# First batch of a fused pre-norm attention and FFN kernel: its normalisation and weight preparation dealt out anew over the engines

### Which function is being tuned?

```python
def _layernorm(x, axis=-1, eps=1e-05):
    m = jnp.mean(x, axis=axis, keepdims=True)
    v = jnp.var(x, axis=axis, keepdims=True)
    return (x - m) / jnp.sqrt(v + eps)
# attention, 16 heads of 16 channels, on layernorm(x)
w = (x @ W_qkv.T).reshape(B, N, h, d).transpose(0, 2, 1, 3)
norm = jnp.sqrt(jnp.sum(w * w, axis=-2, keepdims=True))
w_normed = w / jnp.maximum(norm, 1e-12)
logits = jnp.sum(w_normed * w_normed, axis=-1) * temp[None, :, :]
Pi = jax.nn.softmax(logits, axis=1)
Pi_n = Pi / (jnp.sum(Pi, axis=-1, keepdims=True) + 1e-08)
dots = jnp.einsum('bhn,bhnd->bhd', Pi_n, w * w)[:, :, None, :]
out = -(w * Pi[..., None]) * (1.0 / (1.0 + dots))
x = x + out.transpose(0, 2, 1, 3).reshape(B, N, D) @ W_out.T + b_out
# feed-forward, on layernorm(x)
result = jnp.einsum('bsd,od->bso', x, weight)
pooled = x.reshape(*x.shape[:-1], x.shape[-1] // r, r).sum(axis=-2)   # r = 64
x = x + result + pooled @ disha
```

### Which lines change?

In the prologue alone: DVE, not POOL, works out the variances of batch 0 (four small operations a half, the q weight's centring between them), POOL keeps only the power; ACT sums the rows of the q weight, after an early activation that has its table loaded; of each half of batch 0, ACT normalises two tiles and DVE two; PE turns 44 dummy transposes at its start and 10 more ahead of the first tokens; the loads of the other two weights are issued by the sync engine; and folding, transposing and splitting these weights comes later on DVE, PE and ACT, behind the projection of batch 0. The loop is untouched. The diff, without semaphore and buffer declarations (`FIRST_ACT`, `WARM` and `WARM_AGAIN` are constants):

```diff
     assert CH == 2 and GROUPS == 4 and PAIRS == 4 and HALF == 512 and D == 256
     RING = 4
+    FIRST_ACT = 2
+    WARM, WARM_AGAIN = 44, 10
     FIRST, LAST = -2, B + 2
     LOOP = (2, 2 + (B - 2 - 2) // RING * RING)
...
                             sp.wait_ge(x_loaded[b - 1], 16)
                         sp.dma_start(x_tok[:, (s + 2) % RING], x_dram[b]).then_inc(x_loaded[(s + 2) % RING], 16)
                         if isinstance(b, int) and b == 1:
+                            sp.wait_ge(first_loaded, 16)
+                            sp.dma_start(raw_f[:], ffn_weight.rearrange("(c p) d -> p c d", p=P)).then_inc(f_loaded, 16)
+                            sp.dma_start(raw_o[:], w_out.rearrange("(c p) d -> p c d", p=P)).then_inc(o_loaded, 16)
                             small_loads()
                 if there(i - 2):
                     b = i - 2
...
                                         ALU.pow).then_inc(rstd_ready, 1)
-            pool.wait_ge(first_stats_ready, 1)
-            half_rstd(0, 0, ln1_stats, ln1, first_chain, first_rstd, slice(0, HT))
+            def first_power(h, ready):
+
+                ts = slice(h * HT, (h + 1) * HT)
+                pool.wait_ge(first_var, h + 1)
+                nc.gpsimd.tensor_tensor(ln1["rstd"][:, 0, ts], ln1["var"][:, 0, ts], neg_half[:, ts],
+                                        ALU.pow).then_inc(ready, 1)
+
+            first_power(0, first_rstd)
+            first_power(1, rstd1_ready)
             def step(i, s):
...
             def first_steps():
-                half_rstd(0, 0, ln1_stats, ln1, ln1_chain, rstd1_ready, slice(HT, TILES))
+                pool.sem_inc(ln1_chain, 5)
                 pool.wait_ge(stats1_ready, 2)
                 half_rstd(1, 1, ln1_stats, ln1, ln1_chain, rstd1_ready)
                 pool.wait_ge(xn_ready, 2)
...
                 pool.wait_ge(xn_ready, 6)
                 add_bias(2)
-            pool.wait_ge(stats1_ready, 1)
             first_steps()
             run_steps(pool, step, 2)
...
         def _(act):
             act.dma_start(raw_q[:], w_qkv.rearrange("(c p) d -> p c d", p=P)).then_inc(q_loaded, 16)
             act.dma_start(raw_d[:], disha).then_inc(d_loaded, 16)
-            act.wait_ge(first_loaded, 16)
-            act.dma_start(raw_f[:], ffn_weight.rearrange("(c p) d -> p c d", p=P)).then_inc(f_loaded, 16)
-            act.dma_start(raw_o[:], w_out.rearrange("(c p) d -> p c d", p=P)).then_inc(o_loaded, 16)
+
+            def sum_rows(c):
+
+                nc.scalar.activation(z_scaled[:, c], raw_q[:, c], ACT.Copy, scale=-1.0 / D,
+                                     accum_out=q_negmean[:, c:c + 1]).then_inc(q_summed, 1)
+
+            act.wait_ge(const_chain, 4)
+            nc.scalar.activation(table_probe[:], ones[:, 0:1], ACT.Copy)
+            act.wait_ge(q_loaded, 16)
+            for c in range(CH):
+                sum_rows(c)
             def weight_hi(n, dst, src, scale=1.0):
                 act.wait_ge(wt_staged, n + 1)
...
             def normalise(b, q, slot, h):
                 reach(act, xt_staged, 2 * (b - 1) + h + 1)
-                if isinstance(b, int) and b == 0 and h == 0:
-                    act.wait_ge(first_rstd, 1)
-                elif h == 0 or (isinstance(b, int) and b == 0):
+                if h == 0:
                     reach(act, rstd1_ready, b + 1)
                 for t in range(h * HT, (h + 1) * HT):
                     ins = nc.scalar.activation(xn[:, t], x_tok[:, slot, t], ACT.Copy,
...
                 nc.scalar.activation(expd, shifted[:], ACT.Exp).then_inc(exp_ready, 1)
+            act.wait_ge(first_rstd, 1)
+            for t in range(FIRST_ACT):
+                ins = nc.scalar.activation(xn[:, t], x_tok[:, 0, t], ACT.Copy, scale=ln1["rstd"][:, 0, t:t + 1])
+            ins.then_inc(xn_ready, 1)
             weight_hi(0, wq_hi[:], acc[:, 0], 2.0)
-            normalise(0, 0, 0, 0)
-            normalise(0, 0, 0, 1)
             staged_hi(xt_staged, 1, half(xt_hi, 0), xt_hi_ready)
+            act.wait_ge(rstd1_ready, 1)
+            for t in range(HT, HT + FIRST_ACT):
+                ins = nc.scalar.activation(xn[:, t], x_tok[:, 0, t], ACT.Copy, scale=ln1["rstd"][:, 0, t:t + 1])
+            ins.then_inc(xn_ready, 1)
             staged_hi(xt_staged, 2, half(xt_hi, 1), xt_hi_ready)
             for g in range(GROUPS):
                 save_w(0, 0, g)
+            staged_hi(xt_staged, 3, half(xt_hi, 0), xt_hi_ready)
+            save_rows(0)
             weight_hi(1, wf_hi[:], spread[:, 0:512], 2.0)
             weight_hi(2, wo_hi[:], spread[:, 512:1024])
-            staged_hi(xt_staged, 3, half(xt_hi, 0), xt_hi_ready)
-            save_rows(0)
             act.wait_ge(xn_ready, 3)
             normalise(1, 1, 1, 1)
...
                 if t == TILES - 1:
                     ins.then_inc(stats1_ready, 1)
                 elif t == HT - 1 and isinstance(b, int) and b == 0:
-                    ins.then_inc(first_stats_ready, 1)
+                    ins.then_inc(first_chain, 1)
             def coefficient_step(b, q, n):
...
                         second_stats(i - 1, (s - 1) % 2, 2 * k)
                         second_stats(i - 1, (s - 1) % 2, 2 * k + 1)
+            def first_half_var(h, between):
+
+                ts = slice(h * HT, (h + 1) * HT)
+                nc.vector.tensor_tensor(ln1["diff"][:, 0, ts], ln1_stats[:, 0, ts, 1], ln1_stats[:, 0, ts, 4],
+                                        ALU.subtract).then_inc(first_chain, 1)
+                nc.vector.scalar_tensor_tensor(out=ln1["m2"][:, 0, ts], in0=ln1_stats[:, 0, ts, 2], scalar=D * LN_EPS,
+                                               in1=ln1_stats[:, 0, ts, 5], op0=ALU.add,
+                                               op1=ALU.add).then_inc(first_chain, 1)
+                between(0)
+                dve.wait_ge(first_chain, 3 * h + 3)
+                nc.vector.tensor_tensor(ln1["sq"][:, 0, ts], ln1["diff"][:, 0, ts], ln1["diff"][:, 0, ts],
+                                        ALU.mult).then_inc(first_chain, 1)
+                between(1)
+                dve.wait_ge(first_chain, 3 * h + 4)
+                nc.vector.scalar_tensor_tensor(out=ln1["var"][:, 0, ts], in0=ln1["m2"][:, 0, ts], scalar=4.0 / D,
+                                               in1=ln1["sq"][:, 0, ts], op0=ALU.mult,
+                                               op1=ALU.add).then_inc(first_var, 1)
+
+            def first_normalise(h):
+
+                dve.wait_ge((first_rstd, rstd1_ready)[h], 1)
+                for t in range(h * HT + FIRST_ACT, (h + 1) * HT):
+                    ins = nc.vector.tensor_scalar(xn[:, t], x_tok[:, 0, t], ln1["rstd"][:, 0, t:t + 1], None, ALU.mult)
+                ins.then_inc(first_xn, 1)
+
+            def centre_q(c):
+
+                dve.wait_ge(q_summed, c + 1)
+                nc.vector.tensor_scalar(raw_q[:, c], raw_q[:, c], q_negmean[:, c:c + 1], None,
+                                        ALU.add).then_inc(q_centred, 1)
+
             for t in range(HT):
                 first_stats(0, 0, t)
-            dve.wait_ge(q_loaded, 16)
-            centre_rows(raw_q, q_mean, q_negmean, q_chain, 0, q_centred)
+            dve.wait_ge(first_chain, 1)
+            first_half_var(0, centre_q)
+            first_normalise(0)
             for t in range(HT, TILES):
                 first_stats(0, 0, t)
+            dve.wait_ge(stats1_ready, 1)
+            first_half_var(1, lambda n: None)
             weight_lo(0, wq_lo[:], wq_hi[:], acc[:, 0], 2.0)
-            for t in range(HT):
+            staged_lo(xt_hi_ready, 1, half(xt_lo, 0), half(xt_hi, 0), xt_lo_ready)
+            first_normalise(1)
+            for t in range(TILES):
                 first_stats(1, 1, t)
-            staged_lo(xt_hi_ready, 1, half(xt_lo, 0), half(xt_hi, 0), xt_lo_ready)
-            for t in range(HT, TILES):
-                first_stats(1, 1, t)
-            fold_weights()
             staged_lo(xt_hi_ready, 2, half(xt_lo, 1), half(xt_hi, 1), xt_lo_ready)
             dve.wait_ge(xt_staged, 1)
             dve.wait_ge(rstd1_ready, 2)
...
                 ins = nc.vector.tensor_scalar(xn[:, t], x_tok[:, 1, t], ln1["rstd"][:, 1, t:t + 1], None, ALU.mult)
             ins.then_inc(xn_ready, 1)
             mask_temp()
+            fold_weights()
             for n in range(4):
                 coefficient_step(0, 0, n)
+            staged_lo(xt_hi_ready, 3, half(xt_lo, 0), half(xt_hi, 0), xt_lo_ready)
             weight_lo(1, wf_lo[:], wf_hi[:], spread[:, 0:512], 2.0)
             weight_lo(2, wo_lo[:], wo_hi[:], spread[:, 512:1024])
-            for t in range(HT):
-                first_stats(2, 2, t)
-            staged_lo(xt_hi_ready, 3, half(xt_lo, 0), half(xt_hi, 0), xt_lo_ready)
-            for t in range(HT, TILES):
+            for t in range(TILES):
                 first_stats(2, 2, t)
             softmax(0, 0)
```

(17 more changed lines are left out.)

### Where does the old version spend its time?

The page is one execution under the profiler, slowest core; times in us unless marked ns, Lnnn a source line. Parts: engine busy times, 40 slices in busy tenths (PEclk is TensorE's granted clock), DMA queues, the critical chain, the costliest instruction groups (busy, mean ns, idle before and its releaser), DMA issues.

```text
span 418.2 us, 9066 instructions
## 1 busy us (share of the span) xinstructions
PE 390.1 (93%) x3022; PEld 356.3 (85%) x3022; DVE 343.2 (82%) x878; ACT 305.3 (73%) x600; POOL 305.7 (73%) x314
## 2 busy tenths in 40 slices
PE   0787799999999999999999999999999999999886
PEld 0565689989898999989998998989898998988785
DVE  3679998988888898888888898888889886886865
ACT  1488698696887868696987869697887869575430
POOL 3307599789697878879697878969787878864542
PEclk9999999999999999999999999999999999999999
DMA  7600020503205050401305050310405020202022
GB/s 247 227 23 2 0 102 2 201 2 115 89 2 202 2 201 0 169 31 75 125 0 201 0 201 0 129 72 33 168 0 201 0 103 2 100 2 100 2 103 100
DMA packets 6230, 34.82 MB, mean 83 GB/s; under 512 B 896, under 2 KB 1856, under 8 KB 2368
## 3 DMA queue, kind: packets, MB, share of 16 engines
q1 hardware_dynamic: 5312, 33.69, 21.6%
q10 hardware_dynamic: 896, 0.85, 0.7%
HBM read 17.76 MB, written 16.78 MB: 83 GB/s over the span
## 4 chain that ended last, share of the span: by engine, by line
PE 88%; DVE 7%; ACT 2%; DMA 1%; issue 1%; DVEq 0%; ACTq 0%; SPq 0%
PE acc L936 43%; PE acc L925 20%; PE stage L887 13%; PE spread L887 7%; PE logit L973 4%; DMA x_tok<-in_L_attn_x_dram 1%; DVE ln_stats L612 1%; DVE u_ch L699 1%; DVE w_sq L672 1%; PE logit L887 1%; DVE u_lo L705 1%; DVE x1t_lo L564 1%; DVE xt_lo L564 1%; ACT u_hi L435 0%; PE logit L989 0%
## 5 line engine op out<-in xcount | busy, mean ns | idle before, releaser
L323 POOL TENSOR_TENSOR x<-x,z_scaled 128x512 f32<-128x512 f32 x60 | 77.9, 1313 | 15.7 <-ACT z_scaled L445 15.6
L310 POOL TENSOR_TENSOR u_lo<-u_ch,u_hi 128x1024 fp32r<-128x1024 f32 x29 | 69.7, 2404 | 15.0 <-ACT u_hi L435 14.4
L315 POOL TENSOR_TENSOR x_tok<-x_tok,bias 128x2048 f32<-128x2048 f32 x16 | 73.8, 4614 | 0.0
L417 ACT ACTIVATE x1t_hi<-stage 128x1024 fp32r<-128x1024 f32 x31 | 31.9, 1028 | 43.5 <-PE stage L887 43.5
L466 ACT ACTIVATE xn<-x_tok,ln_rstd 128x256 f32<-128x256 f32 x124 | 53.0, 508 | 5.8 <-POOL ln_rstd L341 5.8
L936 PE MATMUL acc<-wo_hi,u_hi 128*128 128x256 f32 x256 | 53.0, 289 | 3.3 <-DVE u_lo L705 2.3
L936 PE MATMUL acc<-wf_hi,x1t_hi 128*128 128x256 f32 x256 | 55.4, 298 | 0.1
L672 DVE SCALAR_TENSOR_TENSOR w_sq<-w_sq,spread 128x1024 f32<-128x1024 f32 x32 | 39.0, 1220 | 19.8 <-PE spread L887 19.8
L341 POOL TENSOR_TENSOR ln_rstd<-ln_var,neg_half 128x8 f32<-128x8 f32 (+1 forms) x33 | 53.1, 1610 | 2.6
L328 POOL TENSOR_TENSOR ln_m<-ln_stats 128x8 f32<-128x8 f32 (+1 forms) x33 | 6.9, 209 | 63.7 <-DVE ln_stats L738 36.4
L729 DVE TENSOR_TENSOR x<-x_tok,acc 128x512 f32<-128x512 f32 x64 | 42.2, 677 | 11.5 <-PE acc L936 11.5
(11 more groups left out here) (93 smaller groups left out, 947.2 us busy)
## 6 DMA issues: line engine op xcount, KB each, us to landing
x_tok<-in_L_attn_x_dram SPq DMA_DIRECT2D x15, 1024.0 KB, 5.4
out_dram<-x SPq DMA_DIRECT2D x15, 1024.0 KB, 4.2
x_tok<-in_L_attn_x_dram SPq DMA_DIRECT2D x2, 512.0 KB, 6.4
out_dram<-x SPq DMA_DIRECT2D x2, 512.0 KB, 2.6
raw_q<-in_L_attn_W_qkv_dram ACTq DMA_DIRECT2D x1, 256.0 KB, 6.0
raw_f<-in_L_ffn_weight_dram ACTq DMA_DIRECT2D x1, 256.0 KB, 7.5
raw_o<-in_L_attn_W_out_dram ACTq DMA_DIRECT2D x1, 256.0 KB, 7.8
bias<-in_L_attn_b_out_dram SPq DMA_DIRECT2D x1, 128.0 KB
```

Source lines behind the costliest of these rows:

```text
L310: nc.gpsimd.tensor_tensor(u_lo[:, c], u_ch[:, c], u_hi[:, c].bitcast(F32), ALU.subtract).then_inc(u_lo_ready, 1)
L315: nc.gpsimd.tensor_tensor(x_tok[:, slot], x_tok[:, slot], bias[:].unsqueeze(1).to_broadcast([P, TILES, D]), ALU.add).then_inc(biased, 1)
L323: nc.gpsimd.tensor_tensor(x1[:, q, pair], x1[:, q, pair], z_scaled[:, pair], ALU.add).then_inc(out_ready, 1)
```

### How long did it take before?

| what | value |
|---|---|
| time, median of 3 runs | 422.0 us (419.8 to 422.41) |
| profiled execution, its own time | 419.92 us |
| its span in the trace | 418.2 us |
| PE (TensorE matmul) busy | 390.1 us, 93% |
| DVE busy | 343.2 us, 82% |
| POOL busy | 305.7 us, 73% |
| ACT busy | 305.3 us, 73% |
| share of PE in the chain that ended last | 88%, DVE 7% |

### Did it help?

The kernel now needs 2.8% more time.

The kernel became slower: 433.28 us (median of 4 runs, 429.97 to 433.63) against 421.29 us before (median of 4), a ratio of 1.0277 with a 95% interval of 1.0247 to 1.0306. The prediction was 422.5 us, range 419.5 to 425. The profiled execution took 433.01 us, its span is 431.3 us, 13.1 more than the 418.2 before. These 13.1 us compare two single executions, and the one before was a quick one of its kernel (mean granted clock 0.999; executions of this kernel at 0.99 took 420.4 to 421.9 us), so they are 1.1 us more than the 12.0 between the medians.

The account below looks back on a forecast made before the run. The prediction took the loop as PE-bound, its end moving with its start. PE's gain of about 3 us was to be given back by DVE, net 0.6 to 1 us later against 422.0; it stated 422.5 us, range 419.5 to 425.

Parts of the forecast that it names:

- The step that failed: Loop: PE-bound and untouched, so the kernel's end moves by as much as the loop's start does.
- slower by over 1%: Whole kernel: the outcome of a clearly slower time, given a chance of 0.08.
- the forecast's own sum: Whole kernel: a net 0.6 to 1 us later, against 422.0 us.
- PE's gain: PE in the prologue: first projection near 14.2 instead of 16.13 us, batch 0 projected about 3 us earlier, near 22 us.
- The rival on record: PE's start: no speed-up under 44 dummies at 0.25 us, giving about 426 us; slower by over 1% had 0.08.
- DVE gives it back: DVE in the prologue: some 2 us more work and later folding; softmax near 32.6 us, at worst 33.1, instead of 31.95.
- the coefficients: DVE in the prologue: they begin at about 25.7 us, only 0.4 us earlier than the 26.08 before.
- the wait for the FFN weight: DVE between coefficients and softmax: about 1 us of waiting, as the two weights are transposed only behind the logits.

### Why was the prediction wrong?

**The main cause.** The kernel takes 2.8% longer (433.28 against 421.29 us) because the ten instructions by which the change lengthens DVE's prologue move DVE's loop to a place in its instruction stream where each jump back to the loop's start stands still for 4.5 us, as if its instructions had to be fetched again. Ten increments of an unused semaphore, added to the kernel before at the same place and with nothing else, gave 430.51 us and the same two stalls (4.55 and 4.52 us). Seventy of them added to the whole change, which move the loop on by as many places, took both stalls away and gave 421.97 us, a ratio of 1.0041 to the kernel before (1.0016 to 1.0065). In the profiled execution 11.5 of the 13.1 us come at the two jumps: 7.1 of them are PE waiting for the stalled DVE, and 4.5 are PE working at 1.2 in place of 2.4 GHz behind that wait. The prologue adds 1.06 us, and the tail 0.6, whose cause was not looked for.

**The step that failed** was the first: that the loop is untouched, so the end moves by as much as the loop's start does. The loop's code was untouched, its place in DVE's instruction stream was not. The start of the loop moved 1.06 us, the end 13.1. Within an iteration the step was right: away from the jumps the two loops kept pace to 0.06 us. The upper bound of the range, 425 us, and the 0.08 for slower by over 1% hung on this step. Apart from it, the forecast's own sum, 422.0 plus 0.6 to 1 us, gives 422.6 to 423.0, a little above the 422.5 that it states.

The Trainium skill, page "Runtime: NRT & Kernel Launch", section "Instruction fetch mechanics", says that an engine such as DVE holds two blocks of 256 instructions, fetched one after the other, and that a taken branch to a target outside of them has to wait for a fetch. The trace agrees: a 4.5 us idle time at the jump's target, and twice the packets on the instruction queue. The places agree too. Counted with the reads of sums that the profile adds (8 ahead of the loop, 24 in it), DVE's loop is 323 instructions. With sixty increments in the kernel before, and with sixty in the whole change, a further wait of 0.20 and of 2.00 us showed a boundary between blocks at instruction 193. The loop from 120 to 442 (the kernel before) and the loop from 200 to 522 (the change with seventy increments) do not stall. The loops from 130 to 452 (the change, and the kernel before with ten), 180 to 502 (the kernel before with sixty) and 190 to 512 (the change with sixty) all do. So the next boundary lies between 443 and 452, 250 to 259 behind the first, where the 256 of the Trainium skill fits, and a loop that lies over both, in three blocks, is the one that waits.

**PE's gain** was forecast from the dummies and the earlier tokens: first projection near 14.2 in place of 16.13 us, batch 0 projected about 3 us earlier. The first projection began at 13.43 us, and the last pass of batch 0 ended at 21.0 us, some 4 us ahead of the 25.25 before. The mechanism held, a little stronger than forecast: 44 turns took 6.63 us, 0.15 each, and the eight transposes behind them 1.06 instead of 1.97 us. The rival on record, that PE would not speed up under them, did not happen.

**DVE gives it back** was forecast too: coefficients near 25.7 us, softmax at 32.6 to 33.1, the loop 0.6 to 1 us later. Measured were 24.37, 33.04 and 1.06 us later. The end is right, but two terms were mis-sized against each other: the coefficients came 1.3 us sooner than forecast, and the wait for the FFN weight was 2.55 us, not about 1. The reason for the longer wait is a thing that the forecast left out: PE idles 2.32 us ahead of the logits and falls to its lower clock, so that the strips take 1.92 in place of 1.07 us and four transposes 1.12 in place of 0.60. That is 1.4 us, most of what the wait had over the forecast. So the end of the prologue came out right partly by luck: an early start and a longer wait cancelled.

Is it the late weights that give the gain back? Not shown. With the weights put back to their old places, and the stalls taken away by the seventy increments, the kernel took 421.39 us, beside 421.97 with the weights late, with overlapping intervals. The softmax came 1.3 us earlier, but PE's clock was lower on the way to the loop (0.82 of full between 20 and 57 us, 0.86 with the weights late), and the loop began at the same time, 57.7 and 57.6 us. It may be that the prologue is now held by PE's lower clock as much as by DVE; which of them would have to change for the gain to reach the loop stays open.

So the change without its accident comes close to what was forecast: with the seventy idle instructions, whose own cost was not measured apart, it took 421.97 us, 1.0 more than the 420.98 of the kernel before, where 0.6 to 1 had been forecast. That does not rescue the prediction, which was for the kernel as it stood.

### What carries over to other kernels?

Before forecasting a change ahead of a hardware loop, count each engine's instructions ahead of the loop and in it, with those that the profile shows beyond the program's own (here a read behind each DVE instruction that sums its output). A loop of 323 DVE instructions, 299 in the program's count, went from no stall to 4.5 us for each jump back when it was moved by ten, and back to none when it was moved by seventy more. The sign in a profile is an idle time put down to "issue" at the loop's first operation, equal in every iteration, with more packets on the instruction queue; the test costs one line, some idle instructions ahead of the loop where the engine waits anyway, in several amounts, since one amount can miss (sixty did here). Where a tuned kernel is near such an edge, an edit can look worse than it is: by 2 to 4% in the kernels here.

### What did the runs show of the hardware?

- The stall on DVE at a jump back: 4.40 to 4.56 us for each jump, in all the kernels that have it. With a boundary right behind the loop's first operation another 2.00 us follow.
- What decides it is the place of the loop, counted with the reads of sums: 120 to 442 no stall; 130 to 452 stall; 180 to 502 stall; 190 to 512 stall and a second one; 200 to 522 none. One boundary was seen at 193, and the five places put the next between 443 and 452; the loops that stall are those that lie over both. That the wait is for instructions is read from these places and from the packets on the instruction queue, 20 in place of 10; no run shows the buffer itself.
- A stall of one engine costs more than its length: the two of 4.5 us delayed the loop by 5.17 and 6.36 us. PE, which had waited 3.38 us, ran at 1.2 GHz for a while, and that took 1.6 us after the first jump and 2.8 after the second. In the change with sixty increments, where two stalls follow each other, the half step behind the first jump took 11.79 us, 8.13 in the kernel before.
- The clock fell after shorter waits too, but the length of a wait alone does not tell: behind 2.32 us without work ahead of the first logits they ran at the lower level (sixteen strips in 1.92 us), and behind 2.00 us in the kernel before and 2.76 us in the change with seventy increments, both ahead of later logits, they ran at the higher (1.07 us).
- 60 increments of a semaphore fitted into DVE's first 6.4 us: the first statistics still began at 6.40 us, when their tokens had landed.
